# Routed experts: token slots and result rows turned by VectorE in 32x32 squares instead of by TensorE

## The diff under test

VectorE's `transpose` turns every 32x32 square of a tile in its own group of 32 partitions. The slots are loaded with a quarter of the channels (64) in each group of 32 partitions, so that turned squares have channels on all 128 partitions in a permuted order; the rows and columns of the expert weights are permuted to match on the host. Slots: VectorE turns them from SBUF to SBUF, ScalarE rounds, VectorE subtracts. Results: the bias is now a scalar of each partition, added when the product is copied out of PSUM, and VectorE turns the copy. Loads of slots and stores of rows are four transfers of 64-channel (256-byte) pieces in place of two of whole rows.

```diff
-                sp.dma_start(xe[q][:, 0:2, :], r[0:256, :].rearrange("(s p) d -> p s d", p=P)).then_inc(xe_in[q], 16)
-                sp.dma_start(xe[q][:, 2, :], r[SLOT_AT[2]:SLOTS, :]).then_inc(xe_in[q], 16)
+                r = a_slots(e).rearrange("(k j) (n d) -> n j k d", j=SQ, n=4)
+                for n in range(4):
+                    sp.dma_start(xe[q][SQ * n:SQ * (n + 1)], r[n]).then_inc(xe_in[q], 16)
...
-                sp.wait_ge(y_done, Y0 + 2 * e + 2)
-                sp.dma_start(r[0:256, :].rearrange("(s p) d -> p s d", p=P), yE[q][:, 0:2, :]).then_inc(rows_out[q], 16)
-                sp.dma_start(r[256:SLOTS, :], yE[q][TAIL:P, 2, :]).then_inc(rows_out[q], 16)
+                sp.wait_ge(y_turned, e + 1)
+                for n in range(4):
+                    sp.dma_start(r[n], yE[q][SQ * n:SQ * (n + 1)]).then_inc(rows_out[q], 16)
...
-            def turn(e, pair, q, first_bank=0):
-                pe.wait_ge(xe_in[q], 32 * pair + 32)
-                pe.wait_ge(xeT_done, 2 * e + 2)
-                for c in range(DC):
-                    for s, at in enumerate(SLOT_AT):
-                        mm = pe.transpose(bank[first_bank + c][:, at:at + P], xe[q][:, s, c * P:(c + 1) * P], ident)
-                    mm.then_inc(xeT_ready, 1)
...
-            def rows_back(e):
-                pe.wait_ge(yT_done, 2 * e + 2)
-                for s, at in enumerate(SLOT_AT):
-                    for c in range(DC):
-                        mm = pe.transpose(y_bank(s)[:, c * P:(c + 1) * P], yT[:, c, at:at + P], ident)
...
-                hidden(2 * pair + 1, 1, 2 * pair)
-                turn(2 * pair + 2, pair + 1, 0)
+                hidden(2 * pair + 1, 1)
...
+            def turn_slots(e, q, pair):
+                dve.wait_ge(xe_in[q], 64 * pair + 64)
+                dve.transpose(lines(xeT_lo[q]), squares(xe[q])).then_inc(xeT_turned, 1)
+            def rest_rows(e, q):
+                dve.wait_ge(xeT_rounded, e + 1)
+                dve.tensor_tensor(r(xeT_lo[q]), xeT_lo[q], rounded(xeT[q]), ALU.subtract).then_inc(xeT_done, 1)
+            def turn_rows(e, q, pair):
+                dve.wait_ge(rows_out[q], 64 * pair + 64)
+                dve.wait_ge(yT_done, Y0 + 2 * e + 2)
+                dve.transpose(squares(yE[q]), lines(yT)).then_inc(y_turned, 1)
+            def expert(e, q, back=None, ahead=None):
                 for n in range(NF + 2):
-                    if n == 6 and back is not None:
-                        rows_biased(*back)
+                    if n == 1 and back is not None:
+                        turn_rows(*back)
+                    if n == 3 and ahead is not None:
+                        turn_slots(*ahead)
+                    if n == 7 and ahead is not None:
+                        rest_rows(*ahead[0:2])
...
-                if not last:
-                    rest_rows(e + 1, 1 - q)
-                dve.tensor_copy(yT[:, 1, :], bank[7][:, 0:SLOTS]).then_inc(yT_done, 1)
+                dve.tensor_scalar(yT[:, 1, :], bank[7][:, 0:SLOTS], b2[q][:, 1:2], None, ALU.add).then_inc(yT_done, 1)
...
+            dve.wait_ge(heads_used, 13)
+            turn_slots(0, 0, 0)
+            rest_rows(0, 0)
...
+                act.wait_ge(xeT_turned, e + 1)
+                act.copy(r(xeT[q]), xeT_lo[q]).then_inc(xeT_rounded, 1)
...
+                    if n == 5 and not last:
+                        round_rows(e + 1, 1 - q)
...
-                    round_rows(e + 1, 1 - q)
...
-                act.copy(yT[:, 0, :], bank[6][:, 0:SLOTS]).then_inc(yT_done, 1)
+                act.activation(yT[:, 0, :], bank[6][:, 0:SLOTS], ACT.Identity, bias=b2[q][:, 0:1]).then_inc(yT_done, 1)
```

More of the change, by code:

```diff
@@ L36 @@
 SLOTS = 2 * CAP
-SLOT_AT = [0, P, SLOTS - P]
-TAIL = 3 * P - SLOTS
+SQ = 32
+SB = SLOTS // SQ
 W_D, W_B, W_2 = DC * FF, DC * FF + DC * RANK, DC * FF + DC * RANK + NF
@@ L198, in build @@
         swu_hi = part(xn_flat, 1536, D)
-        b2 = [w[:, WPACK + D:WPACK + 2 * D] for w in wexp]
-        xe = [part(arenaC, 5632 + 768 * q, 768, r="p (s d) -> p s d", s=3) for q in range(2)]
+        b2 = [w[:, WPACK + D:WPACK + D + DC] for w in wexp]
+        xe = [part(arenaC, 5632 + 768 * q, 640, r="p (k d) -> p k d", k=SB) for q in range(2)]
         xeT = [part(arenaC, 640 * q, 640, r="p (c n) -> p c n", c=DC) for q in range(2)]
@@ L217, in build, with squares, lines @@
         yT = part(arenaB, 12872, DC * SLOTS, r="p (c n) -> p c n", c=DC)
-        yE = [part(arenaC, 7168 + 768 * q, 768, r="p (s d) -> p s d", s=3) for q in range(2)]
+        yE = [part(arenaC, 7168 + 768 * q, 640, r="p (k d) -> p k d", k=SB) for q in range(2)]
+        def squares(v):
+            return v.rearrange("p k (c i) -> p c k i", c=DC)
+        def lines(v):
+            return v.rearrange("p c (k j) -> p c k j", k=SB)
         wexp_hi = [part(arenaC, 8704, 4096), part(arenaB, 0, 4096)]
@@ L424, in build @@
         s_ready, s_done = sem("s_ready"), sem("s_done")
-        xeT_ready, xeT_done, hid_ready, hid_done = sem("xeT_ready"), sem("xeT_done"), sem("hid_ready"), sem("hid_done")
-        y_ready, yT_done, y_done = sem("y_ready"), sem("yT_done"), sem("y_done")
+        xeT_turned, xeT_done, hid_ready, hid_done = sem("xeT_turned"), sem("xeT_done"), sem("hid_ready"), sem("hid_done")
+        y_ready, yT_done, y_turned = sem("y_ready"), sem("yT_done"), sem("y_turned")
         w_rounded, w_split = sem("w_rounded"), sem("w_split")
@@ L458, in build @@
         ffn_done, silu_done, x_done = sem("ffn_done"), sem("silu_done"), sem("x_done")
-        EXP0, ACC0, VALS0, HID0, Y0, TURN0, ROWS0, GU0, E20 = 4, 4, 1, 0, 2, 2, 32, 2, 8
+        EXP0, ACC0, VALS0, HID0, Y0, ROWS0, GU0, E20 = 4, 4, 1, 0, 2, 64, 2, 8
         SPLIT = [True, True, True, True]
@@ L481, in build @@
         WARM_UP = 12
-        def y_bank(s):
-            return bank[6 + s // 2][:, s % 2 * D:(s % 2 + 1) * D]
         def turned_bank(layer, i):
@@ L524, in load_bias @@
             def load_bias(e, q):
-                sp.dma_start(b2[q], a["b2"][e].to_broadcast([P, D])).then_inc(w2exp0_in[q], 16)
+                sp.dma_start(b2[q], a["b2"][e]).then_inc(w2exp0_in[q], 16)
             with sp.Fori(1, NH // 2) as pair:
@@ L533, in load_slots @@
             def load_slots(e, q):
-                r = a_slots(e)
-                sp.dma_start(xe[q][:, 0:2, :], r[0:256, :].rearrange("(s p) d -> p s d", p=P)).then_inc(xe_in[q], 16)
-                sp.dma_start(xe[q][:, 2, :], r[SLOT_AT[2]:SLOTS, :]).then_inc(xe_in[q], 16)
+                r = a_slots(e).rearrange("(k j) (n d) -> n j k d", j=SQ, n=4)
+                for n in range(4):
+                    sp.dma_start(xe[q][SQ * n:SQ * (n + 1)], r[n]).then_inc(xe_in[q], 16)
             def a_slots(e):
@@ L567, in store_rows @@
             def store_rows(e, q):
-                sp.wait_ge(y_done, Y0 + 2 * e + 2)
-                r = rows_e[bass.ds(e, 1)].rearrange("e r d -> (e r) d")
-                sp.dma_start(r[0:256, :].rearrange("(s p) d -> p s d", p=P), yE[q][:, 0:2, :]).then_inc(rows_out[q], 16)
-                sp.dma_start(r[256:SLOTS, :], yE[q][TAIL:P, 2, :]).then_inc(rows_out[q], 16)
+                sp.wait_ge(y_turned, e + 1)
+                r = rows_e[bass.ds(e, 1)].rearrange("e r d -> (e r) d").rearrange("(k j) (n d) -> n j k d", j=SQ, n=4)
+                for n in range(4):
+                    sp.dma_start(r[n], yE[q][SQ * n:SQ * (n + 1)]).then_inc(rows_out[q], 16)
             with sp.Fori(0, NE // 2 - 1) as pair:
@@ L578, in _ @@
                     load_first(e + 2, q)
-                    sp.wait_ge(y_ready, 4 * e + 2)
+                    sp.wait_ge(y_ready, 2 * e + 2)
                     load_second(e + 2, q)
@@ L807, in _ @@
             for q in range(2):
-                pool.wait_ge(rows_out[q], ROWS0 + 32 * NE // 2)
+                pool.wait_ge(rows_out[q], ROWS0 + 64 * NE // 2)
             for t in range(NT):
@@ L1028, in out_rows @@
                         mm.then_inc(s_ready, 1)
-                if c == DC - 1 and h < NH - LATE:
+                if c == DC - 1 and h < NH - 1:
                     mm.then_inc(heads_used, 1)
@@ L1046, in _ @@
                 out_rows(h, 0)
-                if h == NH - 1:
-                    turn(0, 0, 0, 3)
                 out_rows(h, 1)
-            def rows_back(e):
-                pe.wait_ge(yT_done, 2 * e + 2)
-                for s, at in enumerate(SLOT_AT):
-                    for c in range(DC):
-                        mm = pe.transpose(y_bank(s)[:, c * P:(c + 1) * P], yT[:, c, at:at + P], ident)
-                    if s:
-                        mm.then_inc(y_ready, 1)
             def token_rows():
@@ L1067, in token_rows, with hidden @@
                         mm.then_inc(s_ready, 1)
-            def hidden(e, q, back=None):
+            def hidden(e, q, first=False):
                 pe.wait_ge(w_split, 5 * e + 2)
-                pe.wait_ge(xeT_done, TURN0 + 2 * e + 2)
+                pe.wait_ge(xeT_done, e + 1)
```

(67 more changed lines are left out.)

## What the kernel has to compute

```python
buf = zeros((E, cap, D)).at[e, pos_c].set(xt * keep, mode='drop')
h = gelu(einsum('ecd,edf->ecf', buf, w1) + b1[:, None, :])
y = einsum('ecf,efd->ecd', h, w2) + b2[:, None, :]
a = einsum('ecr,erd->ecd', gelu(einsum('ecd,edr->ecr', buf, wd)), wu)
y = y + a
tok = y[e, minimum(pos_c, cap - 1)]
out = out + tok * keep * w
```

## Baseline

| | before |
|---|---|
| median of 3 runs | 839.54 us (839.54 to 840.06) |
| span of the profiled execution | 837.9 us, its mean granted TensorE clock 1.000 |
| PE busy in the span | 826.0 us (99%) |
| DVE, ACT, POOL busy | 624.9, 478.4, 471.2 us |
| share of PE in the chain that ended last | 88% |
| expert stage, 300 to 440 us: DMA share in slices of 20 us | 0.87, 0.46, 0.51, 0.58, 0.62, 0.26, 0.11 |

### One profiled run, no edit

One profiled execution on the slowest core, in us unless ns is written; L12 is line 12 of the kernel. 1 busy time (PEld: TensorE's weight loads), 2 busy tenths in 40 slices (PEclk: granted clock), 3 DMA queues, 4 the chain that ended last, 5 costly groups with the idle time before them and its releaser, 6 DMA issues.

```text
span 837.9 us, 15615 instructions
## 1 busy us (share of the span) xinstructions
PE 826.0 (99%) x5436; PEld 709.6 (85%) x5436; DVE 624.9 (75%) x1267; ACT 478.4 (57%) x953; POOL 471.2 (56%) x327
## 2 busy tenths in 40 slices
PE   8999999999999999999999999999999999999998
PEld 7888888888867899999999888888889988876688
DVE  6899999999997665665567788687676785436767
ACT  3666666666674565655553475743453435367743
POOL 6676767677684855575757021019948316718820
PEclk9999999999999999999999999999999999999999
DMA  8101010000005385556313150011111010030001
GB/s 340 43 20 38 19 38 19 28 28 19 19 1 188 146 283 184 184 166 193 110 32 94 59 201 14 1 52 51 38 38 38 14 63 1 1 151 4 2 2 51
DMA packets 23345, 62.19 MB, mean 74 GB/s; under 512 B 3137, under 2 KB 13633, under 8 KB 20225
## 3 DMA queue, kind: packets, MB, share of 16 engines
q1 hardware_dynamic: 21760, 57.35, 19.8%
q0 software_dynamic: 1536, 4.20, 1.6%
HBM read 50.00 MB, written 8.39 MB: 70 GB/s over the span
## 4 chain that ended last, share of the span: by engine, by line
PE 88%; DVE 6%; POOL 2%; ACT 2%; issue 1%; DMA 1%; SPq 0%; DVEq 0%; POOLq 0%
PE banks L102 26%; PE banks L104 26%; PE banks L103 26%; PE banks L1387 3%; POOL arenaC L875 1%; PE banks L1373 1%; PE banks L1023 1%; PE banks L967 1%; PE banks L966 1%; DVE x L1457 1%; DVE arenaB L1892 1%; PE banks L888 1%; PE banks L1010 1%; PE banks L1056 1%; DMA arenaC<-in_wqkv 1%
## 5 line engine op out<-in xcount | busy, mean ns | idle before, releaser
L2153 ACT ACTIVATE banks<-banks,small 128x512 f32<-128x512 f32 x128 | 84.9, 664 | 70.8 <-DVE small L1522 70.8
L1522 DVE TENSOR_REDUCE small<-banks 128x1 f32<-128x512 f32 x128 | 86.7, 677 | 4.4 <-PE banks L104 4.4
L104 PE MATMUL banks<-arenaC_rounded,arenaD_rounded 128*128 128x512 f32 (+1 forms) x256 | 89.4, 349 | 0.0
L102 PE MATMUL banks<-xnT_rounded,arenaD_rounded 128*128 128x512 f32 x224 | 87.8, 392 | 1.1 <-POOL arenaC_rounded L741 0.9
L103 PE MATMUL banks<-s_tok_rounded,arenaD_rounded 128*128 128x512 f32 x224 | 87.2, 389 | 0.0
L104 PE MATMUL banks<-xnT_rounded,arenaD_rounded 128*128 128x512 f32 x192 | 74.8, 390 | 0.0
L104 PE MATMUL banks<-xnT_rounded,arenaC_rounded 128*128 128x512 f32 x192 | 74.7, 389 | 0.0
L102 PE MATMUL banks<-arenaC_rounded 128*128 128x512 f32 (+1 forms) x192 | 70.9, 369 | 1.2 <-DVE arenaC L1537 0.6
L1537 DVE SCALAR_TENSOR_TENSOR arenaC<-banks,small,arenaC 128x512 f32<-128x512 f32 x96 | 71.2, 741 | 0.0
L103 PE MATMUL banks<-arenaD_rounded,arenaC_rounded 128*128 128x512 f32 (+1 forms) x192 | 67.9, 354 | 0.0
L727 POOL TENSOR_TENSOR arenaD_rounded<-arenaC,ones 128x512 fp32r<-128x512 f32 x30 | 31.3, 1042 | 47.4 <-DVE arenaC L1537 46.5
(11 more groups left out here) (445 smaller groups left out, 2689.3 us busy)
## 6 DMA issues: line engine op xcount, KB each, us to landing
arenaD<-in_wexp SPq DMA_DIRECT2D x8, 1060.0 KB, 5.8
arenaD<-in_wexp SPq DMA_DIRECT2D x8, 1024.0 KB
arenaC<-in_wqkv SPq DMA_DIRECT2D x16, 384.0 KB, 3.0
arenaD<-in_wexp SPq DMA_DIRECT2D x8, 512.0 KB, 3.6
slots<-arenaB SPq DMA_DIRECT2D x1, 2560.0 KB, 9.9
arenaB<-in_sw SPq DMA_DIRECT2D x1, 2084.0 KB, 7.5
arenaC<-in_wo SPq DMA_DIRECT2D x1, 2048.0 KB, 15.3
arenaC<-slots SPq DMA_DIRECT2D x8, 256.0 KB, 3.2
```

Source lines behind the costliest of these rows:

```text
L102: pe.matmul(o, r(lhs[0]), r(rhs[0]), start=start, stop=False)
L104: return pe.matmul(o, r(lhs[1]), r(rhs[0]), start=False, stop=stop)
L1522: dve.tensor_reduce(negmax[:, n % 4:n % 4 + 1], bank[3 + n % 4][:, :], AX.X, ALU.max, negate=True).then_inc(max_done, 1)
L2153: act.activation(prob[r], prob[r], ACT.Exp, bias=negmax[:, r:r + 1], accum_out=rowsum[:, r:r + 1]).then_inc(exp_done, 1)
```

## On the chip

The edit cost 3.2% of the run time.

The changed kernel takes 866.19 us (865.39 to 869.18, 4 runs) against 839.8 us of the kernel before: the ratio is 1.0321, with a 95% interval of 1.0308 to 1.0334. It is slower by 26.4 us, far outside the range of the prediction. The profiled execution, the longest of the four, took 869.18 us, with a span of 867.2 us.

What follows compares the result with a forecast made beforehand. The prediction took TensorE to set the expert stage's pace: 839.5 - 10.4 (transposes removed) + 4.2 (new waits in seven experts) + 1.5 (start of the stage) = 834.8 us, with a range of 829.5 to 842.0 us.

Steps and rivals of the forecast that it cites:

- TensorE sets the pace of the expert stage: Expert stage: TensorE's matmuls follow with hardly a gap at full granted clock; VectorE, ScalarE and the transfers run beside it.
- a group of six transposes holds it for 0.65 us: TensorE, expert stage: removing sixteen such groups, eight for slots and eight for result rows, saves 10.4 us.
- VectorE gains 2.5 us of work in its loop: VectorE's hidden-tile loop: two turns and a subtraction, about 0.85 us each, replace bias additions of 1.14 us; 1.4 us more.
- TensorE so waits 0.6 us in each of seven experts: Second product, last hidden tiles: 0.65 us of slack is gone, some of the rest absorbed; new wait totals 4.2 us.
- the start of the expert stage costs 1.5 us: Before the first expert: slots pass VectorE, ScalarE, VectorE in series behind a transfer in short pieces; 1.5 us more.
- the turn in squares or the short pieces would be what makes it slower: Slow turn or pieces delaying weights: TensorE waits 1.2 us more in seven experts, 843 us; chance of slower 0.23.

## Review

### Why the prediction was wrong

The main cause of the 26.4 us is one instruction: VectorE's subtraction of 128x640 with both sources in SBUF. It takes 0.82 us when GpSimd is idle and 4.13 us in seven experts, because GpSimd's subtraction of 128x2048 (4.6 us) runs at that time and VectorE stands until it ends. The hidden tiles behind it in VectorE's order are split late; TensorE waits 2.4 us in the second product and then makes its next 13 matmuls in 3.4 us at a granted clock of 0.50. With only the turned slots put into PSUM, so that the subtraction reads one source there, it took 0.815 us in the same place and the kernel 837.24 us against 866.19.

The Trainium skill states this on its page "SBUF — State Buffer", section "SBUF: two separate sides": VectorE and GpSimd share a pair of SBUF ports as an exclusive lock, held for a whole instruction, and a VectorE instruction with two SBUF inputs takes part in it against a GpSimd instruction that reads SBUF. The traces agree, as far as these runs go: 4.13 us with both sources in SBUF, 0.815 us with one in PSUM, 0.82 us between two pieces of GpSimd's subtraction cut into four, and a GpSimd instruction of 0.756 us that lasts 1.32 behind VectorE's.

- That TensorE sets the pace of the expert stage, and that a group of six transposes holds it for 0.65 us, 10.4 us for sixteen groups: borne out for the most part. The last expert, which prepares no other, lost one group and went from 16.27 to 15.80 us in the changed kernel, and the stretch behind it, with one group less, lost another 0.5 us. With the slots' work moved behind the loops an expert, two groups less, took 15.74 us in place of 16.76.
- That VectorE gains 2.5 us of work in its loop, with each turn and the subtraction at 0.85 us by proportion to an addition of 512 elements at 0.68 us: this is the step that failed, in the term for the subtraction. The two turns came out at 0.84 us each, and the subtraction alone at 0.82 us, so the sum of the three durations was right for an idle GpSimd. But the addition that I scaled from reads PSUM; the subtraction reads SBUF twice, while GpSimd is busy for over 10 us of each expert. It took 4.13 us, 3.3 us more than the prediction had, in seven experts.
- That TensorE so waits 0.6 us in each of seven experts, 4.2 us: with the held subtraction it lost 5.1 us in each of six, since 20.57 us is what an expert took and 16.76 less 1.3 what the transposes' removal should have left. The first expert lost 5.2 us, counted from VectorE's copy of its first hidden tile to that of the second half of its product (19.30 us, against 14.78 before less 0.65). With the subtraction moved behind the loop an expert took 16.36 us, 4.2 us less; the wait of 2.4 us and the 1.6 us that the lower clock cost are 4.0 of them. Even then the loss was 0.9 us an expert, more than the 0.6 forecast (0.6 in the first), and with the slots' work behind the loops 0.3.
- That the start of the expert stage costs 1.5 us: so it was with the subtraction moved behind the loop, but not in the changed kernel. VectorE's copy of the first hidden tile stands at 300.65 before; with one group of transposes less ahead of it 300.0 was due. It came at 301.49 with the subtraction moved and at 303.55 in the changed kernel: 1.5 and 3.5 us late. In the changed kernel's profiled execution TensorE's wait there was 1.96 us, and the granted clock fell to 0.50 behind it, which it did not with the subtraction moved (a wait of 1.6 us) or the slots turned into PSUM (1.8 us).
- That the turn in squares or the short pieces would be what makes it slower: neither accounts for the 26.4 us. The turn took 0.84 us, where 0.86 us is the estimate for a copy of its size from VectorE's copy of 128x512 at 0.69 us, and every one of the four other kernels, at 833 to 837 us, kept the 256-byte pieces. What the pieces cost alone was not measured.

With 0.9 us for each of six experts, 0.6 for the first and 1.5 for the start, the prediction's sum would be 839.5 - 10.4 + 6.0 + 1.5 = 836.6 us; with the subtraction behind the loop the kernel took 837.1. So what the sum lacked is the hold of the subtraction.

With the held subtraction out of the way the change is worth 2.4 to 3.5 us (the 3.5 with a start about 1 us sooner that the edit does not explain), and 6.6 us with the slots' work out of the loops; as written it costs 26.4.

### What to carry to other kernels

Before work goes to VectorE, look not only at its busy share but at where both sources of each new instruction lie, and at what GpSimd runs at that moment: a subtraction of two SBUF tiles went from 0.82 to 4.13 us under a GpSimd instruction of 4.6 us. Three small edits took TensorE's wait for it away with the same work: a source in PSUM, a place where VectorE idles anyway, or GpSimd's instruction in four. Where an engine makes, in a loop, the tiles that the bottleneck waits for, put its work for the next round behind the loop: with the turn, the rounding and the subtraction of the next slots there, each of six experts took 0.64 us less.

### What the runs showed of the hardware

VectorE's turn of 128x640 float32 in 32x32 squares took 0.84 us into SBUF and 0.85 us into PSUM, about what a subtraction of that size took when nothing held it (0.82 us). The hold-up between VectorE and GpSimd goes both ways and changes hands between instructions, not within one: with GpSimd's subtraction cut into four, one piece lasted 1.90 us instead of 1.29 when VectorE's subtraction came in front of it, and the subtraction ended 0.7 us behind GpSimd's running instruction, whether 3.4 or 1.3 us of it were left. A wait of 2.4 us on TensorE was followed by about 3.4 us at a granted clock of 0.50, so the wait cost some 1.6 us more (13 matmuls at 0.27 us from start to start in place of 0.15).
